# A two-layer graph attention kernel: minus mean times rstd moved to POOL, the score copy moved to ACT, and new instruction orders

## What was changed

DVE's `center` and `center2` are gone. POOL multiplies the means by -1 and then by rstd behind each power. The copy of the raw scores into the first part, on POOL before, is done by ACT (`copy_scores`), and the first subtraction on POOL reads the raw scores instead of the copy; `ab_parts` waits for both. The lists of opening, step and closing of TensorE, POOL, ACT and DVE are in a new order. Where the step begins within a graph's work has been shifted as well, so that some calls have moved to the neighbouring step. Below are the new functions, and the step of TensorE and of POOL; the lists of the other engines and the openings and closings are reordered in the same way. A constant tile of -1 is added on POOL.

```diff
@@ -219,6 +223,13 @@
         def b_cols(g, k):
             cols = xl2[:, :, F1 + 1:F1 + 2] if k == LAST_BATCH else xl1[g % 2][:, :, AB + H:AB + 2 * H][:, :, heads_of(k)]
             return cols.rearrange("p b n -> p n b")
+
+        def raw_scores(g, layer):
+            return xl2[:, :, F1:] if layer else xl1[g % 2][:, :, AB:]
+
+        def last_of(g, layer):
+
+            return ("xl2", g, NB - 1) if layer else ("xl1", g, NB - 1, 1)
 
         def upper(t):
 
@@ -343,6 +354,7 @@
             def ab_parts(g, layer):
                 if not live(g):
                     return
+                pe.wait_ge(scores_copied[layer], nth(1, g, 0))
                 pe.wait_ge(ab_parts_ready[layer], nth(1, g, 0))
                 part_rows_of(take("ab_parts", g, layer), score_tile[layer])
 
...
             def step(t):
-                a_row(t - 3, 3)
-                hid_rows(t - 4, 0)
-                product2(t - 5, 0)
+                product2(t - 5, 1)
+                hid_rows(t - 4, 1)
+                product2(t - 5, 2)
+                hidden0(t - 2, 0)
                 b_row(t - 3, 2)
-                s_row(t - 1)
-                hid_rows(t - 4, 1)
-                hidden0(t - 2, 0)
-                product2(t - 5, 1)
                 hid_rows(t - 4, 2)
                 hidden0(t - 2, 1)
                 hid_rows(t - 4, 3)
-                product2(t - 5, 2)
+                product2(t - 5, 3)
                 c_parts(t - 3, 0)
                 xl2_block(t - 4, 0)
                 c_row(t - 3, 0)
-                product2(t - 5, 3)
                 xl2_block(t - 4, 1)
                 c_row(t - 3, 1)
                 b_row(t - 3, 3)
                 xl2_block(t - 4, 2)
                 x1_rows(t - 2, 0)
+                c_row(t - 3, 2)
+                x1_rows(t - 2, 1)
                 xl2_block(t - 4, 3)
-                x1_rows(t - 2, 1)
+                xl1_half(t - 2, 0, 0)
                 head(t - 3, 0, 0)
-                xl1_half(t - 2, 0, 0)
+                ab_parts(t - 4, 1)
+                xl1_half(t - 2, 0, 1)
+                a_row(t - 4, LAST)
+                b_row(t - 4, LAST)
+                xl1_half(t - 2, 1, 0)
+                head(t - 3, 0, 1)
+                xl1_half(t - 2, 1, 1)
+                c_row(t - 3, 3)
+                xl1_half(t - 2, 2, 0)
+                head(t - 3, 1, 0)
+                xl1_half(t - 2, 2, 1)
+                c_row(t - 4, LAST)
+                xl1_half(t - 2, 3, 0)
+                head(t - 3, 1, 1)
+                xl1_half(t - 2, 3, 1)
+                head(t - 3, 2, 0)
                 wa0_rows(t)
-                c_row(t - 3, 2)
-                xl1_half(t - 2, 0, 1)
-                head(t - 3, 0, 1)
-                xl1_half(t - 2, 1, 0)
-                ab_parts(t - 4, 1)
-                c_row(t - 3, 3)
-                xl1_half(t - 2, 1, 1)
-                head(t - 3, 1, 0)
-                xl1_half(t - 2, 2, 0)
-                b_row(t - 4, LAST)
-                a_row(t - 4, LAST)
-                xl1_half(t - 2, 2, 1)
-                head(t - 3, 1, 1)
-                xl1_half(t - 2, 3, 0)
-                head(t - 3, 2, 0)
-                xl1_half(t - 2, 3, 1)
+                ab_parts(t - 2, 0)
                 head(t - 3, 2, 1)
-                ab_parts(t - 2, 0)
-                c_row(t - 4, LAST)
-                head(t - 3, 3, 0)
                 a_row(t - 2, 0)
                 b_row(t - 2, 0)
+                head(t - 3, 3, 0)
+                a_row(t - 2, 1)
+                gather0(t - 1, 0)
                 head(t - 3, 3, 1)
-                a_row(t - 2, 1)
+                b_row(t - 2, 1)
                 mask_rows(t, 0)
                 a_row(t - 2, 2)
-                gather0(t - 1, 0)
+                gather0(t - 1, 1)
                 mask_rows(t, 1)
-                b_row(t - 2, 1)
-                gather0(t - 1, 1)
+                a_row(t - 2, 3)
+                product2(t - 4, 0)
+                s_row(t)
+                hid_rows(t - 3, 0)
...
@@ -831,10 +844,6 @@
 
             def cut_parts(of, parts, ready):
 
-                if of is not None:
-                    nc.gpsimd.tensor_copy(parts[0], of).then_inc(first_cut, 1)
-                    cuts[0] += 1
-                of = parts[0] if of is None else of
                 nc.gpsimd.tensor_tensor(parts[1], of, upper(of), ALU.subtract).then_inc(first_cut, 1)
                 cuts[0] += 1
                 pool.wait_ge(first_cut, cuts[0])
@@ -843,126 +852,130 @@
             def cut_ab(g, layer):
                 if not live(g):
                     return
-                if layer:
-                    ring.emptied(pool, "xl2", g, NB - 1)
-                    of = xl2[:, :, F1:]
-                else:
-                    ring.emptied(pool, "xl1", g, NB - 1, 1)
-                    of = xl1[g % 2][:, :, AB:]
+                ring.emptied(pool, *last_of(g, layer))
+                of = raw_scores(g, layer)
                 cut_parts(of, [scores[layer][:, i, :, :] for i in range(PARTS)], ab_parts_ready[layer])
 
             def cut_c(g, k):
                 if not live(g):
                     return
                 pool.wait_ge(shift_ready[0], batches(g, k))
-                cut_parts(None, [shift[k][:, i, :, :] for i in range(PARTS)], c_parts_ready)
+                cut_parts(shift[k][:, 0, :, :], [shift[k][:, i, :, :] for i in range(PARTS)], c_parts_ready)
 
             def rstd_1(g):
                 if not live(g):
                     return
                 pool.wait_ge(var_ready, nth(1, g, 0))
                 nc.gpsimd.tensor_tensor(rstd[:], var_eps[:], minus_half[:], ALU.pow).then_inc(rstd_ready, 1)
+                nc.gpsimd.tensor_tensor(neg_mean[:], moments[:, :, 0], minus_one[:], ALU.mult).then_inc(rstd_ready, 1)
+                pool.wait_ge(rstd_ready, nth(2, g, 1))
+                nc.gpsimd.tensor_tensor(nmr[:], neg_mean[:], rstd[:], ALU.mult).then_inc(nmr_ready, 1)
 
             def rstd_2(g):
                 if not live(g):
                     return
                 pool.wait_ge(var2_ready, nth(1, g, 0))
                 nc.gpsimd.tensor_tensor(rstd2[:], var_eps2[:], minus_half[:], ALU.pow).then_inc(rstd2_ready, 1)
+                nc.gpsimd.tensor_tensor(neg_mean2[:], moments2[:, :, 0], minus_one[:], ALU.mult).then_inc(rstd2_ready, 1)
+                pool.wait_ge(rstd2_ready, nth(2, g, 1))
+                nc.gpsimd.tensor_tensor(nmr2[:], neg_mean2[:], rstd2[:], ALU.mult).then_inc(nmr2_ready, 1)
 
...
             def step(t):
-                joints(t - 3, 0)
-                cut_c(t - 3, 0)
-                rstd_1(t - 2)
-                masked(t - 3, 1, 0)
-                masked(t - 3, 1, 1)
-                masked(t - 3, 2, 0)
-                masked(t - 3, 2, 1)
-                cut_ab(t - 4, 1)
-                masked(t - 3, 3, 0)
-                masked(t - 3, 3, 1)
-                rstd_2(t - 5)
-                masked(t - 4, LAST, 0)
-                joints(t - 4, LAST_BATCH)
                 masked(t - 4, LAST, 1)
                 cut_ab(t - 2, 0)
-                self_mask_T(t - 1)
-                self_mask(t - 2)
+                rstd_2(t - 5)
                 masked(t - 2, 0, 0)
                 masked(t - 2, 0, 1)
+                masked(t - 2, 1, 0)
+                masked(t - 2, 1, 1)
+                joints(t - 2, 0)
+                cut_c(t - 2, 0)
+                masked(t - 2, 2, 0)
+                rstd_1(t - 1)
+                self_mask_T(t)
+                masked(t - 2, 2, 1)
+                self_mask(t)
+                cut_ab(t - 3, 1)
+                masked(t - 2, 3, 0)
+                masked(t - 2, 3, 1)
+                joints(t - 3, LAST_BATCH)
+                masked(t - 3, LAST, 0)
...
@@ -1099,6 +1113,12 @@
                 u = ring.full_for(act, "wa0_parts")
                 nc.scalar.copy(wa0_part_rows[:], u.bank[:].bitcast(BF16)[:, 0:P]).then_inc(u.free, 1)
 
+            def copy_scores(g, layer):
+                if not live(g):
+                    return
+                ring.emptied(act, *last_of(g, layer))
+                nc.scalar.copy(scores[layer][:, 0, :, :], raw_scores(g, layer)).then_inc(scores_copied[layer], 1)
+
             def ab_parts_out(g, layer):
                 if not live(g):
...
@@ -1497,13 +1526,6 @@
                 dve.wait_ge(moments_ready, nth(1, g, 0))
                 nc.vector.tensor_scalar(var_eps[:], moments[:, :, 1], EPS, None, ALU.add).then_inc(var_ready, 1)
 
-            def center(g):
-                if not live(g):
-                    return
-                dve.wait_ge(rstd_ready, nth(1, g, 0))
-                nc.vector.scalar_tensor_tensor(out=nmr[:], in0=moments[:, :, 0], scalar=-1.0, in1=rstd[:],
-                                               op0=ALU.mult, op1=ALU.mult).then_inc(nmr_ready, 1)
-
```

(233 more changed lines are left out.)

615 lines of the change are left out of this document (254 added, 361 removed).

## The computation

```python
def first(h, W, a, adj):                 # one head
    Wh = h @ W
    e = leaky((Wh @ a1)[:, :, None] + (Wh @ a2)[:, None, :])
    attention = softmax(where(adj > 0, e, -9e15), axis=1)
    return leaky(einsum('bij,bjf->bif', attention, Wh))

def gat_layer(x, mask, W, a_src, a_dst, bias):
    xl = (x @ W).reshape(B, N, H, F)
    asrc, adst = einsum('bnhf,hf->bnh', xl, a_src), einsum('bnhf,hf->bnh', xl, a_dst)
    e = leaky_relu(asrc[:, :, None, :] + adst[:, None, :, :], 0.2)
    attn = softmax(where(mask[..., None], e, -1e9), axis=1)
    return einsum('bsdh,bshf->bdhf', attn, xl) + bias

x = layernorm(x + first(x, W0, a0, adj))
h = elu(gat_layer(x, mask, W1, src1, dst1, b1))       # 4 heads of 128
h = gat_layer(h, mask, W2, src2, dst2, b2)            # 1 head of 256
out = layernorm(x + h)
```

## Where the time went without the edit

| what | value |
|---|---|
| median of three runs | 953.99 us |
| the profiled execution's time | 954.76 us |
| its span in the trace | 953.0 us |
| TensorE matmul busy | 889.0 us (93%) |
| TensorE weight loads busy | 742.5 us (78%) |
| DVE busy | 814.8 us (85%) |
| ACT busy | 744.4 us (78%) |
| POOL busy | 470.2 us (49%) |

### Profiler output for the unedited kernel

How to read it: one execution, slowest core, us unless ns; L and a number is a source line. 1 busy time by engine, 2 the same in 40 slices (tenths; PEclk the granted TensorE clock), 3 DMA queues, 4 the chain that set the end, 5 groups by cost and what they waited for, 6 DMA issues and landing times.

```text
span 953.0 us, 17078 instructions
## 1 busy us (share of the span) xinstructions
PE 889.0 (93%) x5873; PEld 742.5 (78%) x5873; DVE 814.8 (85%) x2202; ACT 744.4 (78%) x1442; POOL 470.2 (49%) x412
## 2 busy tenths in 40 slices
PE   1788999999999999999999999999999999999974
PEld 1465887887878788787878889787888978798863
DVE  5688889989899898989989898998989898888852
ACT  2648879787978888797888879788887978976851
POOL 2027634563626566362746536274653627746511
PEclk9999999999999999999999999999999999999997
DMA  7121001011011111100111110111111000000010
GB/s 248 46 88 45 2 23 45 23 45 45 4 43 45 45 45 45 45 18 32 42 45 45 45 45 32 21 39 46 45 45 45 2 23 1 23 23 1 2 44 23
DMA packets 28677, 37.40 MB, mean 39 GB/s; under 512 B 944, under 2 KB 20016, under 8 KB 28592
## 3 DMA queue, kind: packets, MB, share of 16 engines
q1 hardware_dynamic: 28592, 36.31, 12.0%
HBM read 27.92 MB, written 8.39 MB: 38 GB/s over the span
## 4 chain that ended last, share of the span: by engine, by line
PE 62%; DVE 22%; issue 8%; POOL 3%; ACT 2%; DMA 2%; SPq 0%; POOLq 0%; DVEq 0%; ACTq 0%
PE bank L393 18%; PE bank L298 10%; PE bank L339 10%; PE bank L429 6%; PE bank L312 5%; DVE logit L1554 5%; PE bank L253 4%; DVE junk L1542 4%; PE bank L418 3%; PE bank L405 3%; DVE stats L1491 2%; DVE stats L1600 2%; DVE xl L1530 1%; POOL score_tile L835 1%; PE bank L281 1%
## 5 line engine op out<-in xcount | busy, mean ns | idle before, releaser
L821 POOL TENSOR_TENSOR logit<-logit,mask 128x1024 f32<-128x1024 f32 x160 | 353.7, 2232 | 129.0 <-ACT logit L1086 129.0
L393 PE MATMUL bank<-xl,logit 128*128 128x129 f32 x2048 | 249.9, 276 | 0.0
L393 PEld LDWEIGHTS bank<-xl,logit 128*128 128x128 f32 x2048 | 243.9, 192 | 5.0 <-issue 0.5
L1086 ACT ACTIVATE logit<-bank,xl 128x512 f32<-128x512 f32 x320 | 198.9, 694 | 27.4 <-PE bank L253 27.4
L1554 DVE TENSOR_TENSOR logit<-logit,bank 128x1024 f32<-128x1024 f32 x160 | 191.2, 1212 | 21.1 <-PE bank L242 15.0
L1542 DVE CUSTOM_DVE_ANT_0 junk<-bank,mask_T 128x512 bf16<-128x512 f32 x320 | 200.9, 682 | 4.4 <-PE bank L253 3.9
L339 PE MATMUL bank<-w_t,x1T 128*128 128x258 f32 (+1 forms) x512 | 135.0, 390 | 1.6 <-DVE top L1542 1.4
L429 PE MATMUL bank<-xl,logit 128*128 128x257 f32 x512 | 124.1, 386 | 3.8 <-ACT logit L1123 3.8
L418 PE MATMUL bank<-w_t,hid_T 128*128 128x259 f32 x512 | 123.8, 385 | 1.3 <-DVE hid_T L1576 1.3
L298 PE MATMUL bank<-attn,xs 128*128 128x512 f32 x256 | 118.9, 609 | 0.6 <-ACT xs L1046 0.6
L429 PEld LDWEIGHTS bank<-xl,logit 128*128 128x128 f32 x512 | 94.7, 193 | 16.2 <-ACT logit L1123 4.4
(11 more groups left out here) (110 smaller groups left out, 1296.0 us busy)
## 6 DMA issues: line engine op xcount, KB each, us to landing
adj_t<-in_adj_dram SPq DMA_DIRECT2D x16, 1024.0 KB, 5.2
x_t<-in_x_dram SPq DMA_DIRECT2D x16, 512.0 KB, 4.1
out_dram<-out_t SPq DMA_DIRECT2D x16, 512.0 KB, 5.0
w_t<-in_L_gnn_W_dram SPq DMA_DIRECT2D x3, 256.0 KB, 6.3
w_t<-in_L_gnn_W_dram SPq DMA_DIRECT2D x1, 512.0 KB, 6.0
hid_T<-in_L_gnn_a_dram SPq DMA_DIRECT2D x1, 256.0 KB, 4.6
hid_T<-in_L_gnn_att_src_dram SPq DMA_DIRECT2D x1, 256.0 KB, 6.3
hid_T<-in_L_gnn_att_dst_dram SPq DMA_DIRECT2D x1, 256.0 KB, 6.4
```

The lines of the kernel that those rows point to most:

```text
L393: last = nc.tensor.matmul(u.bank[:, j * D1:(j + 1) * D1], logit[n][:, k, q * P:(q + 1) * P], xl1[g % 2][:, k, n * D1:(n + 1) * D1], start= ...
L821: nc.gpsimd.tensor_tensor(logit[n][:, b, :], logit[n][:, b, :], mask[g % 4][:, b, :], ALU.add).then_inc(masked_ready[layer], 1)
L1086: last = nc.scalar.activation(logit[n][:, b, :], u.bank[:], ACT.Prelu, bias=a_col(g, n, b), alpha=SLOPE)
```

## On the chip

New time over old: 0.9961, so close to no change.

| what | before | after |
|---|---|---|
| median of seven runs | 953.99 us | 950.61 us |
| the profiled execution's time | 954.76 us | 950.77 us |
| its span in the trace | 953.0 us | 949.0 us |
| TensorE matmul busy | 889.0 us | 885.2 us |
| DVE busy | 814.8 us | 783.5 us |

The kernel is faster by 0.39%: the ratio of the times is 0.9961, with a 95% interval of 0.9952 to 0.9971.

What follows compares the result with a forecast made beforehand. The prediction took TensorE to bound the kernel in the middle of the run. It summed 954 - 6 (waits) - 2 (opening) + 1 (new waits) = 947 us, range 938 to 957.

Steps and rivals of the forecast that it cites:

- 6 us won in TensorE's waits: Over the run: nearly all of TensorE's 8.4 us of waits for the rows of scores would go, winning 6 us.
- 2 us won in the opening: Before 137 us, where TensorE idles 35.2 us: moving the second graph's masks and gathers around may win 2 us.
- nothing in the closing: After 905 us, where TensorE idles 18.6 us: the same chain stays apart from the copy, with no gain counted.
- 1 us lost to new waits: Small waits brought in by the new orders, taken back from the gain as a guess of 1 us.
- TensorE's 6.5 us of idle time in the middle: Between 200 and 764 us TensorE is busy 557.49 of 564.00 us, so reordering can win at most 6.5 us.
- the wait for the parts: TensorE's wait for the score rows, 0.45 us on average in the middle; ACT's copy makes them ready some 0.9 us earlier.
- the moves are cheap on POOL and ACT: In the middle, added small products and copies fall on engines with idle time: POOL 264 us, ACT 90 us.
- The strongest way to the other side: TensorE waits for ACT or POOL each step, 1 us more in each of 16 graphs: about 964 us; slower had 0.11.

## Review

### Why the prediction was right in its direction and range, and wrong in its sum

The forecast was 947 us, and 950.6 us was measured, inside its range of 938 to 957 but within 0.5% of before, where the forecast gave a chance of 0.27. The main cause of the measured outcome: the new orders, with the two moves in them, shortened the regular step (the distance of the same TensorE instruction in two steps) from 55.30 to 54.18 us, 12.4 us over eleven steps, and the new opening and closing gave back 5.3 and 3.1 us. Neither half does it alone: with the moves in the old orders the kernel took 958.98 us, and with the new orders and no moves 957.0 us.

That the sum came within 4 us is luck. It was 6 us won in TensorE's waits, 2 us won in the opening, nothing in the closing and 1 us lost to new waits; the steps won 12.4 and the edges lost 8.4.

**That reordering can win at most TensorE's 6.5 us of idle time in the middle: wrong, it won 12.4 us over about the same stretch.** The forecast took TensorE's busy time as fixed work. The ends of matmuls in the profile are modelled, and they cover short waits. In the step before, eight matmuls starting at 401.96 us are followed by the next piece 2.03 us later, and eight of the same kind, at 404.48 us, 1.76 us later; no wait is shown:

```profile
401.96 1.97 PE L418 MATMUL bank<-w_t,hid_T 128*128 128x259 f32 x8
403.99 0.66 PE L323 MATMUL bank<-ident,x 128*128 128x128 f32 x4
404.48 1.92 PE L418 MATMUL bank<-w_t,hid_T 128*128 128x259 f32 x8
406.24 0.60 PE L323 MATMUL bank<-ident,x 128*128 128x128 f32 x4
```

There is a second such hidden gap of 0.27 us (four matmuls at 408.46 us, followed 1.14 us later, elsewhere in the step 0.87). The two and the 0.61 us in front of the parts, of which the profile shows 0.46 (a spacing of 2.40 us for sixteen matmuls that is 1.79 where nothing is waited for), make up the 1.12 us of the step, to within 0.03. The kernel after has none of the three in its regular steps. The Trainium skill, in "Perfetto Trace Analysis", section "Identifying the Most-Contended Engine", warns that matmul busy time is not a good measure of how close a kernel is to its limit; this trace agrees, with a step shortened by 1.12 us where only about 0.65 us of idle time was shown.

**That the wait for the parts goes because a copy of 1137 ns leaves POOL: the wait went, the reason was wrong.** That copy costs 209 ns. The rest was a collision with DVE's conversion of the next mask, 1.2 us long. With only the copy and the products moved and the old orders kept, the subtraction behind the copy inherited the collision (1150 ns, 235 before) and the kernel took 958.98 us, 5 us more than before. With only the mask made two calls later, it took 945.4 us, 8.2 us less than the 953.56 us that the kernel before took beside it. With the new orders and the copy left on POOL it also took 209 ns, and TensorE did not wait for the parts in the steps: the orders part the two, and the move of the copy brought nothing there. In that order one of DVE's other long instructions, the product of ELU, meets POOL. The Trainium skill, in "SBUF — State Buffer", section "Who interferes with whom", says that VectorE and GpSimd share a port pair, that an instruction of VectorE in a two-port mode and one of GpSimd exclude each other for as long as the first of them runs, and that an instruction of VectorE with two inputs in SBUF contends with one of GpSimd that reads SBUF. The durations agree: for the mask, 1137 against 209 ns on POOL, and for the product of ELU, which has two inputs in SBUF (390.04 to 391.26 us in one step after): an addition of POOL that starts beside it at 390.21 us took 1.14 us, where it took 229 ns before. Which mode an instruction ran in the traces do not show.

**That the moves are cheap on POOL and ACT, which have time to spare: wrong in the old order.** Idle time was there. But with the moves DVE's small `var_eps` began just behind the start of one of POOL's masking pieces, instead of near the end of one, and took 2092 ns instead of 577. DVE was late by as much with the transposed input of TensorE's next products, and TensorE waited 0.48 us more in each step. With the mask out of the way the moves still cost 8.2 us (953.58 against 945.4), of which the steps hold only about half. In the new order they are worth 0.19 us per step, 0.14 of it in front of the rows that ACT normalises, since ACT no longer waits for DVE's product of mean and rstd. The 6.4 us between 957.0 us without and 950.6 us with them includes places of DVE's products that were picked for that run, one of which took 2093 ns where it had taken 166.

**That the opening wins 2 us: wrong, it lost 5.3.** TensorE idles 4.1 us more before 137 us, and the rest is longer matmuls. In the trace the new order leaves TensorE waiting for the scaled inputs of graph 1:

```profile
44.60 0.39 PE L264 MATMUL bank<-wa_part_rows,pick_last 128*128 128x128 bf16 x4
51.69 6.20 PE L309 MATMUL bank<-attn,xs 128*128 128x512 f32 x8 [6.70 <-ACT xs L1060]
```

Behind that idle time the eight matmuls take 6.20 us, where eight of the same form at 35.43 us took 3.65. Their mean granted clock is 0.58, so they ran mostly at the 1.2 GHz level of the two (1.2 and 2.4 GHz):

```profile
51.70:57.70 6.00, 6.00 (x8) 2.50 (x9) 2.79 (x16) 2.81 (x5) 1.77 (x2) 0.58 0.32 120
```

Putting ACT's `mix0` of graph 0 behind the exponentials of graph 1 changed nothing (950.82 us), since ACT then waited for the maxima of graph 1 on DVE. That those are late because the rows for graph 1 (`wa0_rows(1)`) now stand behind the first gather on TensorE, whose first product of 5 us comes ahead of them, is read from the trace and was not tried, so the cause of the loss stays open beyond that.

**That the closing stays: wrong, it lost 3.1 us.** TensorE waits 2.60 us at 846.85 us for a bank that DVE empties late. Emptying it earlier gave 950.61 us, no gain: the wait turned into one of 1.89 us for the maxima that DVE does next. That DVE's chain for graph 13's last layer sets the time there fits, but is not shown. The moves may have a part in it: in the old orders they alone lengthened the closing by 3.0 to 3.1 us, with the mask in its old place or later. How the loss divides between orders and moves in the kernel after stays open, for the new orders without the moves had a closing 1.8 us longer still.

**The strongest way to the other side,** that TensorE would wait for ACT or POOL in each step, did not come in the new order. The moves alone did bring such waits in the old one, 0.48 us for the late `x1T` and 0.34 us for the parts, though not for the masked logits that the forecast had in mind.

### What to carry to other kernels

Before an instruction is moved because it is slow, look at what the other engine does in the same microsecond, and at the same form elsewhere in the trace: a 128x32 copy of 1137 ns beside a 1.2 us conversion was a 209 ns copy, and moving the conversion by two calls was worth more than the whole change. When a pipeline is reordered, price opening, step and closing apart, with a mark that comes once per step: here the edges left 4.0 us of the 12.4 that the steps had won. Take the step's floor from the closest spacing of like matmuls, not from TensorE's busy share.

### What the runs showed of the hardware that was not expected

- A blocked instruction shows as a long one, not as idle time before it: POOL's 128x32 copy 209 or 1137 ns, its 128x32 subtraction 235 or 1150 ns, its 128x16 addition 229 or 1144 ns, a 128x512 bf16 product 1161 or 2140 ns; DVE's `var_eps` of 128x4 elements 170 ns in the first norm and 577 or 2092 in the second. Each pair has one form and differs in what runs beside it. For the copy and the subtraction that was tried, by moving the mask; for the others it is read from what overlaps in the traces.
- DVE's long instructions pay too: the product of ELU on 128x1024 elements took 2.04 us where it started beside POOL's masking (432.30 us, before) and 1.22 us in the same step where it did not (439.94 us); POOL's next masking piece, started at 433.22 us beside it, took 3.12 us instead of 2.1. The mean of the product fell from 1630 to 1212 ns with the new orders.
- The block passes on. With the copy gone, the subtraction started beside the mask and took 1150 ns in its place.
- An engine with idle time left can still be too busy for a small move: POOL had 264 us of idle time in the middle. With the two moves alone it was busy there for 302.8 us in place of 300.0, the 15 us of products that DVE lost came back as 15 us more of the blocked `var_eps`, and the kernel became 0.50% slower.
